# Row attention's output projection with held weights, causal attention normalised by diagonal matrices, and the state-space stage's first chunk normalised at its start

## What was changed

In row attention `wo` becomes the weights and the gated output moves, 512 columns at once, which gives the projection turned; ScalarE copies it to SBUF, and four transposes turn it back. `ps_t` takes the place of the second `ps_h`. In causal attention the exponentials sum themselves with `accum_out`, VectorE takes the reciprocals of 8 sums per row, GpSimd scales an identity by them, and the transposes become products of the exponentials with these diagonal matrices. The products with ones are gone, and scores and exponentials run one step further ahead. Both loops are unrolled. In `mamba` the clearing of three buffers moves to GpSimd, and the norm of chunk 0 moves ahead of the preparation of the weights. The diff (the removed copy of three moved functions is cut):

```diff
--- before.py
+++ after.py
@@ -559,14 +559,17 @@
         yt = sb("yt3", [P, 2, R, P])
         v = sb("v", [P, 2, R, 2, 256])
         sig = sb("sig3", [P, 2, 2, 2, R, P])
-        og = sb("og", [P, 2, 2, 2, P])
+        og = sb("og", [P, 2, 2, 2, R, P])
+        ot = sb("ot3", [P, R * P])
         res = sb("res3", [P, 2, 2 * R, D])
         ps_p = [[kit.ps(c, f"ps_p3{x}{j}", [P, 512]) for j in range(2)] for x in range(2)]
         ps_o = [kit.ps(c, f"ps_o3{b}", [P, 2, 2, P]) for b in range(2)]
-        ps_h = [kit.ps(c, f"ps_h3{b}", [P, 2 * R, D]) for b in range(2)]
+        ps_t = kit.ps(c, "ps_t3", [P, R * P])
+        ps_h = kit.ps(c, "ps_h3", [P, 2 * R, D])
         yt_ready, proj, proj_out, o_done, og_out, h_done, h_out, stored = (
             sem(n) for n in ("yt_ready3", "proj3", "proj_out3", "o_done", "og_out", "h_done", "h_out", "stored3"))
         v_in = sem("v_in3")
+        ot_done, ot_out = sem("ot_done3"), sem("ot_out3")
         block = kit.block(c)
         side = (slice(0, D), slice(D, P))
 
@@ -577,12 +580,8 @@
 
         def groups(eng, step):
 
-            for g in range(-1, 1):
+            for g in range(-1, GROUPS):
                 step(g, g % 2)
-            with eng.Fori(0, (GROUPS - 2) // 2) as n:
-                for b in range(2):
-                    step(n * 2 + 1 + b, (1 + b) % 2)
-            step(GROUPS - 1, (GROUPS - 1) % 2)
 
         def there(g, n):
             return not isinstance(g, int) or 0 <= g + n < GROUPS
@@ -628,6 +627,11 @@
         @block.scalar
         def _(act):
 
+            def turned(g):
+                hold(act, ot_done, g + 1)
+                hold(act, h_done, g)
+                act.activation(ot[:], ps_t[:], ACT.Copy).then_inc(ot_out, 1)
+
             def step(g, b):
                 if there(g, 1):
                     n, x = g + 1, (b + 1) % 2
@@ -639,15 +643,18 @@
                         for j in range(2):
                             done = act.activation(sig[:, x, half, j], ps_p[half][j][:].rearrange("p (i t) -> p i t", i=R), ACT.Sigmoid, bias=bg[:, half:half + 1])
                         done.then_inc(proj_out, 1)
+                if there(g, -1):
+                    turned(g - 1)
 
             groups(act, step)
+            turned(GROUPS - 1)
 
         @block.vector
         def _(dve):
 
             def residual(g, b):
-                hold(dve, h_done, g * R + R)
-                dve.tensor_tensor(res[:, b], ps_h[b][:], bo[:].unsqueeze(1).to_broadcast([P, 2 * R, D]), ALU.add)
+                hold(dve, h_done, g + 1)
+                dve.tensor_tensor(res[:, b], ps_h[:], bo[:].unsqueeze(1).to_broadcast([P, 2 * R, D]), ALU.add)
                 dve.drain()
                 hh = H[:, bass.ds(g * 2 * R, 2 * R), :]
                 dve.tensor_tensor(hh, hh, res[:, b], ALU.add).then_inc(h_out, 1)
@@ -657,9 +664,10 @@
                     for i in range(R):
                         hold(dve, proj_out, g * 2 + 2)
                         hold(dve, o_done, g * R + i + 1)
-                        hold(dve, h_done, g * R + i - 1)
-                        dve.tensor_tensor(og[:, i % 2], ps_o[i % 2][:], sig[:, b, :, :, i, :], ALU.mult).then_inc(og_out, 1)
-                        if i == 1 and there(g, -1):
+                        if i == 0:
+                            hold(dve, ot_done, g - 1)
+                        dve.tensor_tensor(og[:, b, :, :, i, :], ps_o[i % 2][:], sig[:, b, :, :, i, :], ALU.mult).then_inc(og_out, 1)
+                        if i == 3 and there(g, -1):
                             residual(g - 1, (b + 1) % 2)
 
             groups(dve, step)
@@ -688,13 +696,22 @@
                                            start=True, stop=True, tile_position=(0, 32 * q), **skip)
                 mm.then_inc(o_done, 1)
 
-            def out_rows(g, b, i):
-                hold(pe, og_out, g * R + i + 1)
-                if i == 0:
-                    hold(pe, h_out, g - 1)
-                for j in range(2):
-                    for half in range(2):
-                        mm = pe.matmul(ps_h[b][:, 2 * i + j, :], og[:, i % 2, half, j, :], wo[:, half, :], start=(half == 0), stop=(half == 1), **skip)
+            def out_turned(g, b):
+
+                hold(pe, og_out, g * R + R)
+                hold(pe, ot_out, g)
+                for half in range(2):
+                    for j in range(2):
+                        mm = pe.matmul(ps_t[64 * j:64 * j + 64], wo[:, half, :], og[:, b, half, j].rearrange("p i t -> p (i t)"), start=(half == 0), stop=(half == 1),
+                                       tile_position=(0, 64 * j), **skip)
+                mm.then_inc(ot_done, 1)
+
+            def out_rows(g):
+
+                hold(pe, ot_out, g + 1)
+                hold(pe, h_out, g)
+                for i in range(R):
+                    mm = pe.transpose(ps_h[:, 2 * i:2 * i + 2, :].rearrange("p j d -> p (j d)"), ot[:, P * i:P * i + P], wts.ident[:])
                 mm.then_inc(h_done, 1)
 
             def step(g, b):
@@ -703,13 +720,14 @@
                         attend(g, b, i)
                     if there(g, 1) and i in (1, 2):
                         project(g + 1, (b + 1) % 2, i - 1)
-                    if there(g, 0) and i > 0:
-                        out_rows(g, b, i - 1)
                     if i == 0 and there(g, -1):
-                        out_rows(g - 1, (b + 1) % 2, R - 1)
+                        out_turned(g - 1, (b + 1) % 2)
+                    if i == 2 and there(g, -1):
+                        out_rows(g - 1)
 
             groups(pe, step)
-            out_rows(GROUPS - 1, (GROUPS - 1) % 2, R - 1)
+            out_turned(GROUPS - 1, (GROUPS - 1) % 2)
+            out_rows(GROUPS - 1)
 
 
 
@@ -744,7 +762,6 @@
         wa, wb, wo, ropeq, ropek = wts.qkv_a, wts.qkv_b, wts.causal_o, wts.ropeq, wts.ropek
         identb = sb("identb4", [P, P], BF16)
         mask = sb("mask", [P, P], BF16)
-        ones = sb("ones4", [P, 48])
         cen = sb("cen4", [P, 2, 2, D])
         sq = sb("sq4", [P, 2, D])
         u = sb("u4", [P, 2, 2, D])
@@ -759,20 +776,22 @@
         v = sb("v4", [P, 4, 2, 4, 48])
         mx = sb("mx4", [P, 2, 4])
         nm = sb("nm4", [P, 2, 4])
-        E = sb("E4", [P, 2, 4, 3 * P])
+        E = sb("E4", [P, 3, 4, 3 * P])
         ET = sb("ET4", [P, 3, 4, P])
-        rsum = sb("rsum4", [P, P])
+        total = sb("total4", [P, 3, 2, 4])
+        share = sb("share4", [P, 3, 2, 4])
+        diag = sb("diag4", [P, 2, 2, 4, P])
         yt = sb("yt4", [P, P])
         ps_s = kit.ps(c, "ps_s", [P, 4, 512])
         ps_t = kit.ps(c, "ps_t4", [P, 2, 4, P])
         ps_a = kit.ps(c, "ps_a4", [P, 512])
         ps_b = kit.ps(c, "ps_b4", [P, 512])
         names = ("rows_in cen_ready sq_ready var_ready u_ready ht_done ht_out proj q_out k_half k_out v_out scores nm_ready "
-                 "exps t_done t_outa t_outd y_done yt_out o_done o_out mask_ready").split()
+                 "exps share_ready diag_ready t_done t_outa t_outd y_done yt_out o_done o_out mask_ready").split()
         s = {n: sem(n + "_4") for n in names}
         block = kit.block(c)
         SCALE = 16 ** -0.5
-        AHEAD, BEHIND, ROUND = 5, 1, 4
+        AHEAD, BEHIND, ROUND = 5, 1, 12
 
         def need(eng, name, value):
 
@@ -783,14 +802,7 @@
 
             def at(b, n):
                 return not isinstance(b, int) or 0 <= b + n < SEQ
-            first = 1
-            loops = (SEQ - AHEAD - first) // ROUND
-            for b in range(-AHEAD, first):
-                step(b, b % ROUND, at)
-            with eng.Fori(0, loops) as i:
-                for r in range(ROUND):
-                    step(i * ROUND + first + r, (first + r) % ROUND, at)
-            for b in range(first + loops * ROUND, SEQ + BEHIND):
+            for b in range(-AHEAD, SEQ + BEHIND):
                 step(b, b % ROUND, at)
 
         @block.sync
@@ -823,6 +835,14 @@
                     n = b + 3
                     need(pool, "k_half", n + 1)
                     pool.tensor_tensor(k[:, (r + 3) % 2], kt[:, 0], kt[:, 1], ALU.add).then_inc(s["k_out"], 1)
+                if at(b, 1):
+
+                    n = b + 1
+                    need(pool, "share_ready", n + 1)
+                    need(pool, "t_done", (n - 1) * 3)
+                    for half_ in range(2):
+                        d = pool.tensor_tensor(diag[:, (r + 1) % 2, half_], ident[:].unsqueeze(1).to_broadcast([P, 4, P]), bcast(share[:, (r + 1) % 3, half_], P), ALU.mult)
+                    d.then_inc(s["diag_ready"], 1)
 
             steps(pool, step)
 
@@ -831,20 +851,21 @@
             dve.sem_inc(s["rows_in"], 16)
             dve.sem_inc(s["o_out"], 1)
             dve.memset(v[:], 0.0)
-            dve.memset(ones[:], 0.0)
             dve.drain()
-            dve.memset(ones[:, 16:32], 1.0)
             dve.tensor_copy(identb[:], ident[:])
             dve.tensor_copy(mask[:], maskf[:])
             dve.drain().then_inc(s["mask_ready"], 1)
 
             def step(b, r, at):
```

(135 more changed lines are left out.)

## The program it belongs to

```python
def _L0_attn_ref(m, gamma, beta, Wq, Wk, Wv, Wg, bg, Wo, bo):   # attention across sequences
    ...
    g = sigmoid(mn @ Wg + bg).reshape(N, L, H, C)
    att = softmax(einsum('slhc,tlhc->sth', q, k) * scale, axis=1)
    o = einsum('sth,tlhc->slhc', att, v) * g
    return o.reshape(N, L, H * C) @ Wo + bo                     # H * C = 256, output 64

def _L0_ffn_ref(x, ...):                                        # causal attention, then experts
    ...                                                         # 4 heads of 16, rotary q and k
    att = softmax(where(causal, scores, -1e30), axis=-1)
    y = einsum('bhts,bhsd->bhtd', att, v).transpose(0, 2, 1, 3).reshape(Bx, Tx, Cx)
    x = x + y @ wo.T
    ...

h = h + _L0_attn_ref(_layernorm(h), ...)
h = h + _L0_ffn_ref(_layernorm(h), ...)
h = h + _L1_attn_ref(_layernorm(h), ...)                        # state-space layer
h = h + _L1_ffn_ref(_layernorm(h), ...)
```

## Baseline

| | before |
|---|---|
| median of 3 runs | 3362.6 us (3355.08 to 3363.53) |
| the profiled execution's own time | 3359.64 us |
| its span | 3357.7 us |
| busy: TensorE, its weight loads, VectorE, ScalarE, GpSimd | 69%, 44%, 58%, 35%, 43% |
| matmuls and weight loads of row attention's output part (L687) | 564 to 725 us |
| GpSimd's powers of causal attention (L815), 64 times | 738.1 to 1199.6 us |
| state-space stage, first instruction to first transpose of chunk 0 | 1928.3 to 1951.7 us |
| granted clock of TensorE: 640 to 720 us, 800 to 1200 us | 1.00, 1.00 |

### Its profile

How to read it: one execution, slowest core, us unless ns; L and a number is a source line. 1 busy time by engine, 2 the same in 40 slices (tenths; PEclk the granted TensorE clock), 3 DMA queues, 4 the chain that set the end, 5 groups by cost and what they waited for, 6 DMA issues and landing times. The chain is left out here.

```text
span 3357.7 us, 62925 instructions
## 1 busy us (share of the span) xinstructions
PE 2329.8 (69%) x17860; PEld 1480.9 (44%) x17868; DVE 1936.5 (58%) x4611; ACT 1179.4 (35%) x2349; POOL 1438.2 (43%) x1574
## 2 busy tenths in 40 slices
PE   2656658978888869999999954545333331799990
PEld 1434335756666653333333322212123220788880
DVE  2222233438888867777777658888878883011115
ACT  0222212216666643334344346666611110122220
POOL 6777772013333323333333210000007777577771
PEclk9778778989999989999999976766555555555555
DMA  3122122421000004344433512122200000445545
GB/s 70 50 62 59 53 62 86 125 80 30 13 0 0 0 11 96 85 85 85 85 85 85 192 50 88 66 110 75 90 26 25 26 25 26 109 127 129 132 109 150
DMA packets 231184, 240.11 MB, mean 72 GB/s; under 512 B 128411, under 2 KB 171705, under 8 KB 221823
## 3 DMA queue, kind: packets, MB, share of 16 engines
q1 hardware_dynamic: 156031, 180.51, 19.8%
q0 software_dynamic: 30720, 29.62, 3.6%
q10 hardware_dynamic: 44288, 28.32, 3.0%
HBM read 176.46 MB, written 64.03 MB: 72 GB/s over the span
## 5 line engine op out<-in xcount | busy, mean ns | idle before, releaser
L283 POOL DMA_INDIRECT gath<-in_emb,rows_now x384 | 395.1, 1029 | 128.6 <-issue 128.6
L2351 POOL DMA_INDIRECT ys_dram<-y,to x320 | 314.6, 983 | 129.0 <-issue 93.2
L1308 ACT ACTIVATE gate<-ps_g 128x512 f32<-128x512 f32 (+2 forms) x352 | 210.0, 597 | 352.8 <-PE ps_u L1370 277.3
L2021 POOL DMA_INDIRECT xs_dram<-rows,slot_now x256 | 263.5, 1029 | 113.8 <-issue 113.5
L1369 PE MATMUL ps_g<-flt,dense_up 64*128 64x512 f32 x512 | 268.8, 625 | 26.6 <-DVE hid L1244 26.6
L1370 PE MATMUL ps_u<-xw,dense_up 64*128 64x512 f32 x512 | 269.8, 628 | 0.0
L1151 POOL TENSOR_TENSOR hid<-up,wide_r 126x512 f32<-126x512 f32 (+1 forms) x96 | 125.4, 1309 | 250.7 <-DVE up L1244 244.8
L2334 DVE COPY y<-ps_y 128x256 f32<-128x256 f32 x80 | 34.0, 425 | 337.3 <-PE ps_y L2382 337.3
L1244 DVE TENSOR_TENSOR hid<-ps_u,gate 128x512 f32<-128x512 f32 x256 | 171.7, 687 | 98.1 <-ACT gate L1308 71.9
L376 DVE COPY qk<-ps_qk 128x512 f32<-128x512 f32 (+1 forms) x68 | 44.8, 660 | 242.7 <-PE ps_qk L451 242.7
L1567 POOL TENSOR_TENSOR rs<-var,half 128x16 f32<-128x16 f32 x8 | 25.0, 3129 | 360.0 <-DVE var L1722 360.0
(11 more groups left out here) (379 smaller groups left out, 6344.6 us busy)
## 6 DMA issues: line engine op xcount, KB each, us to landing
wide_x<-wexp SPq DMA_DIRECT2D x64, 512.0 KB, 7.4
wide_r<-wexp SPq DMA_DIRECT2D x256, 84.0 KB
row_values<-v_now SPq DMA_DIRECT2D x16, 1024.0 KB, 4.0
v<-row_values SPq DMA_DIRECT2D x16, 1024.0 KB, 4.8
Bb<-bc_dram SPq DMA_DIRECT2D x16, 1024.0 KB, 4.7
Cb<-bc_dram SPq DMA_DIRECT2D x16, 1024.0 KB, 5.5
w<-in_moe_w ACTq DMA_DIRECT2D x160, 96.0 KB
w<-in_moe_w SPq DMA_DIRECT2D x160, 96.0 KB
```

The lines of the kernel that those rows point to most:

```text
L283: pool.indirect_dma_start(gath[:, b, n, t, :], None, a[f"emb{n + 2}"], bass.IndirectOffsetOnAxis(ap=rows_now[:, b, n, t:t + 1], axis=0), b ...
L1308: act.activation(gate[r, j % 4], ps_g[r, j % 3], ACT.Silu).then_inc(s["gated"], 1)
L2021: pool.indirect_dma_start(xs, bass.IndirectOffsetOnAxis(ap=slot_now[:, q, j, t:t + 1], axis=0), rows[:, q, j, t, :], None).then_inc(s["sca ...
L2351: pool.indirect_dma_start(ys.rearrange("p t d -> (p t) d"), bass.IndirectOffsetOnAxis(ap=to[:, b, t:t + 1], axis=0), y[:, b, t, :], None, ...
```

## Expected

It took TensorE to bound row attention, opening VectorE memsets the state-space stage, and a cycle through GpSimd's diagonals causal attention: 3362.6 - 35 - 11 + 65 = about 3381 us; predicted 3380 us, range 3338 to 3415.

## Measured

Change in run time: +2.0%.

The changed kernel takes 3424.07 us (median of 4 runs, 3423.68 to 3426.08); the kernel before took 3359.63 us beside it. The ratio is 1.0195, 95% interval 1.0183 to 1.0207: slower by 64 us. The forecast was 3380 us, with a range up to 3415 us. Its direction was right, its size was not.

A forecast was written before the change was run, and what follows sets the result against it.

The forecast's parts named there:

- 1.02 us more a step: Causal attention: about 8.35 us a step against a mean of 7.33 us, over 64 steps plus 65 us.
- a cycle through GpSimd's multiplies for the diagonals: Causal attention: turns 1.9 us, projection 1.06, rotary products 1.6, add 0.75, diagonals 2.8, signal 0.2; about 8.35 us a step.
- the add of k: Causal attention: GpSimd's 128x256 add, 0.72 us; the diagonal multiplies stand behind it, and it closes the new cycle.
- a second cycle: Causal attention: ScalarE's accumulator reads alone would give 7.8 to 8.1 us a step.
- the step that failed: Row attention: fewer TensorE weight loads save 2 to 2.4 us a group, over 16 groups about 35 us.
- a small wait for the gated output: Row attention: a wait allowed for within the group's saving of 2 to 2.4 us, given no size of its own.
- the held-weights product: Row attention: four products of 512 columns, counted as 1.7 us a group from the gate projection's 0.9 us for two.
- the transposes back: Row attention: four transposes a group after the 512-column products, counted as 0.45 us.
- The state-space stage: Memsets moved to GpSimd and the norm hidden behind pow and weight preparation bring the first transposes forward by about 11 us.

## Review

### Why the prediction was right in direction and wrong in size

**The main cause.** The change made the kernel 64 us slower because causal attention's steps grew: the stage took 519.2 us instead of 461.5 us, 57.7 us more. A step of 7.22 us now takes 8.29 us, which would be 67 us over the stage; but the loop before also had longer steps (a round of four took 29.6 us, not 28.9 us), and hardly any are left in the unrolled code, which by this count gives about 11 us back. With causal attention put back alone the kernel took 3366.2 us, within 0.3% of the kernel before. The step grew because work was added, twice, on the cycle that runs from the scores over VectorE's maxima and ScalarE's exponentials to the next scores, which have a single buffer: accumulator reads behind the exponentials, and turns made of two TensorE passes instead of one, for whose copy ScalarE waits in between. With both taken away the stage fell by 67.2 us to 452.0 us, below its 461.5 us before the change. With the reads alone taken away it fell by 22.6 us, with the doubled turns alone by 14.9 us. Of the 29.7 us that are missing in the sum of these two, about 16 us, by an estimate from the steps at full clock (7.80 us), went to TensorE's granted clock, which fell to 0.93 to 0.97 when only the turns were halved; the other 14 us are what each cause hid of the other.

**Causal attention: number near, reason wrong.** The forecast was 1.02 us more a step, 65 us in all; it came to 57.7 us. But it put this down to a cycle through GpSimd's multiplies for the diagonals, estimated from the add of k as 1.4 us each (its terms add up to 8.31 us, and it wrote 8.35). The multiplies took 1.04 us each, and with half of them left out the kernel took 3425.3 us, unchanged. The forecast named ScalarE's accumulator reads as a second cycle and gave it 7.8 to 8.1 us; that cycle was the one that ruled, at 8.29 us, since the wait for the doubled third turn also lies on it. GpSimd's cycle had room: its diagonals were ready 0.86 us before the turns, and where turns do wait for diagonals they start 0.30 us after them, so by an estimate from these rows that cycle was 8.29 - 0.86 + 0.30, about 7.7 us long. That the number came near was luck: the oversized length of one cycle was nearly the true length of the other.

**Row attention: the step that failed.** The forecast was 35 us less; it came to 16.3 us more, and this miss of 51 us is larger than the whole error of 44 us, of which causal attention took 7 us back. The forecast counted TensorE's work and a small wait for the gated output, and nothing for the copy on ScalarE. The work was sized a little low: the held-weights product takes 1.94 us against 1.7 us, the transposes back 0.63 us against 0.45 us. What was missed is where the copy between them stands in ScalarE's program. It is ready when the product ends, but in order behind two gate activations, the second of which waits for a projection of the next group. TensorE therefore stood idle for 2.2 to 2.3 us in a group, 31.8 us in the stage, and the granted clock fell from 1.00 to 0.93 between 600 and 700 us, where TensorE had worked without a pause before. With the copy put ahead of the activations, and nothing else, the stage fell from 194.8 to 165.8 us, the clock stood at 1.00 again, and the kernel took 3400.2 us. That is 12.7 us better than the stage before the change, and still not the 35 us of the forecast. Part of the rest was never there: four batches of 0.97 us less 1.7 and 0.45 us are 1.7 us a group, 28 us and not 35 us. The other part, about 1 us in most groups, is lost where the first mixing of the next group waits. By the code and the trace it waits for the load of `v`, which SyncE issues behind a store that waits for the residual, and the change had moved the residual to the end of the group. No run tested that.

**The state-space stage: right.** With memsets moved to GpSimd and the first norm moved ahead, the forecast was 11 us less. The first copy of chunk 0's tokens came 10.6 us sooner after the stage's start (13.9 us instead of 24.5 us), and the stage gave 11.3 us.

**What gives the size.** Forecast 65 - 35 - 11 = 19 us, measured 57.7 + 16.3 - 11.3 = 62.7 us in the same three stages.

**The price of turning by a product.** Twelve fp32 transposes of a step left 12 records in the trace, the twelve products with diagonal matrices 24, and eight blocks took 2.05 us instead of 1.09 us. The Trainium skill has, on the page "Perfetto Trace Analysis", section "Transposes": "Ensure logical transpose operations use transpose, as opposed to a standard matmul." The traces agree for this case, with the numbers above.

### What to carry to other kernels

Before pricing new work by its engine, walk the step's cycle through its single buffer and ask which of the new instructions lie on it: VectorE lost 49 us of work here, and the step still grew. An instruction put into the program of an engine is priced by what stands in front of it and what that waits for, so write down the new order of each engine and its waits. That holds for SyncE's loads and stores too. When one of two causes is taken away and gives little, take both away before calling either small, and look at the granted clock of each run first.

### What the runs showed of the hardware

An idle stretch of TensorE can cost more than itself. In row attention a pause of about 2.3 us in each group brought the granted clock from 1.00 to 0.93, that is, to the lower of its levels, 1.2 instead of 2.4 GHz, for part of the time: two mixings took 3.31 us at 670.98 us, and 1.96 us at 659.75 us. In causal attention the clock fell when TensorE's work was made less. With transposes in place of the products with diagonals, and nothing else changed, its busy time fell from 45 to 40 us in 50 us and the granted clock to 0.93 to 0.97, and single steps rose from 7.80 to as much as 9.8 us. With the accumulator reads gone too it was busy 42.6 us in 50 us, and the clock held at 1.00. The Trainium skill, page "TensorE: Matmul & The Clock Gate", section "What's actually happening", says that the throttled state is the default and that activity releases the throttle. The traces of row attention agree: from 600 to 700 us the granted clock was 0.93 with TensorE busy 79.5 us of 100, and 1.00 with 90.1 us (the copy put ahead) and with 100.0 us (before the change).

Reading an accumulator on ScalarE is recorded as 0.20 us, but because it overlaps with its neighbours it adds only about 0.09 us: exponentials of 128x256 started 0.45 us apart with their reads and about 0.36 us apart without. Leaving out all eight reads of a step took 0.36 us off it, the price of the four that lay on its cycle.

GpSimd multiplied an identity by a broadcast of 128x512 in 1.04 us, where its add of 128x256 took 0.73 us. The forecast's length, worked out in proportion from the other shape, was a third too high.
